# Four changes to a four-layer kernel: a loop in layer 1's attention, layer 1's experts turned a pair later, the order of VectorE in layer 2, and layer 3's scatter paced by its scores

## What was changed

Layer 1's attention runs its first seven groups as a loop of the sequencer on PE, ACT and DVE. In layer 1's experts `h` is turned two pairs after its gate product and the last product comes three pairs after it; the copy of the turned `h` goes from DVE to ACT, DVE makes `h` one pair later, and blocks arrive 8 at a time in 2 buffers where they arrived 4 at a time in 3. In layer 2 DVE takes the reciprocal of the running sums in two halves, behind the logits and the weights `wt`, where it was one instruction ahead of the logits; PE's `turn_out` goes ahead of both v projections, and ACT's and POOL's orders are shifted to match. In layer 3 POOL issues two stores after each block of scores, where it issued all 32 in a row.

```diff
@@ -652,7 +652,7 @@
             scores(0, 0, first=True)
-            for g in range(GROUPS - 1):
+            with pe.Fori(0, GROUPS - 1) as g:
                 scores(g, 1)
                 values(g, 0)
                 scores(g + 1, 0)
@@ -683,7 +683,7 @@
             key_rows(0, 1)
             act.wait_ge(ones, 1)
             value_rows(0, 0)
-            for g in range(GROUPS - 1):
+            with act.Fori(0, GROUPS - 1) as g:
                 weights(g, 0)
                 key_rows(g + 1, 0)
                 value_rows(g, 1)
@@ -718,7 +718,7 @@
                 dve.wait_ge(tile_done, n + 1)
             mask(0, 0)
-            for g in range(GROUPS - 1):
+            with dve.Fori(0, GROUPS - 1) as g:
                 mask(g, 1)
                 finish(g, 0)
                 mask(g + 1, 0)
@@ -842,7 +842,7 @@
     FILL = {n: k for k, n in enumerate("s q k v0 v1 g0 g1 kt et rt hv".split())}
     taken_by = ("s_clipped", "q_copied", "k_copied", "v_copied", "v_copied", "gate_ready", "gate_ready",
                 "k_tok_ready", "e_tok_ready", "r_tok_ready", "hv_step")
-    per_unit = {"v_copied": 2, "gate_ready": 2, "hv_step": 3, "v_ready": 2, "g_ready": 2, "tanh_ready": 2}
+    per_unit = {"v_copied": 2, "gate_ready": 2, "hv_step": 3, "v_ready": 2, "g_ready": 2, "tanh_ready": 2, "r_ready": 2}
     def bank(name):
         return ring[FILL[name] % 3]
@@ -895,6 +895,11 @@
                 pool.wait_ge(s["ex_ready"], u + 1)
                 pool.wait_ge(s["r_tok_ready"], u + 1)
                 pool.tensor_tensor(wt[:], ex[:], r_tok[:, k % 2], ALU.mult).then_inc(s["er_ready"], 1)
+                if u and split_in(0, (u - 1) % PER) and not ((u - 1) % PER == 5 and last_round(u - 1)):
+                    before = (u - 1) % PER
+
+                    pool.wait_ge(s["wt_ready"], u + 1)
+                    rest_of_weights(split_in(0, before)[0], u - 1 + 2 * B - before % B)
                 pool.wait_ge(s["ms_step"], 2 * (u + 1))
                 pool.tensor_tensor(rstd[:], ms[:], core.consts[:, C_HALF:C_HALF + 8], ALU.pow
@@ -905,8 +910,6 @@
                                    gate[:, k % 2].rearrange("t c (h v) -> t c h v", h=2),
                                    rstd[:].rearrange("t (h c) -> t c h", h=2).unsqueeze(3).to_broadcast(
                                        [P, NCH, 2, DV]), ALU.mult).then_inc(s["gr_ready"], 1)
-                if split_in(0, k) and not (k == 5 and last_round(u)):
-                    rest_of_weights(split_in(0, k)[0], u + 2 * B - k % B)
             rounds(pool, unit)
@@ -962,7 +965,7 @@
             def turn(fill, src, need, done, u):
                 ring_free(fill, u)
-                pe.wait_ge(s[need], u + 1)
+                pe.wait_ge(s[need], per_unit.get(need, 1) * (u + 1))
                 for t in range(NCH):
                     ins = pe.transpose(bank(fill)[:, t * P:(t + 1) * P], src[:, t * P:(t + 1) * P], core.ident)
                 ins.then_inc(s[done], 1)
@@ -1086,10 +1089,9 @@
                 chunk_sums(u, k)
                 project("s k q")
                 ok(u, k)
-                project("v0")
                 if not first:
                     turn_out(u - 1)
-                project("v1")
+                project("v0 v1")
                 if not first:
                     emit(u - 1, (k - 1) % PER)
@@ -1149,14 +1151,14 @@
                 if not last:
                     project_e(n, kn)
                     project_q(n, kn)
-                    project_v(n, kn, 0)
                 if not first:
                     emit(u - 1)
                 if not last:
-                    project_v(n, kn, 1)
+                    project_v(n, kn, 0)
                 act.wait_ge(s["logit_step"], 3 * (u + 1))
                 act.activation(ex[:], lg[:], ACT.Exp).then_inc(s["ex_ready"], 1)
                 if not last:
+                    project_v(n, kn, 1)
                     project_g(n, kn, 0)
                 copy("w_turned", u + 1, wT[:], pc[:], "wT_ready")
                 if not last:
@@ -1196,8 +1198,11 @@
                 dve.wait_ge(s["e_ready"], u + 1)
                 dve.tensor_tensor_scan(rT[:], ones[:], eT[:, k % 2], 0.0, ALU.mult, ALU.add).then_inc(s["c_ready"], 1)
+
+            def project_r(u, half):
+                cols = slice(half * (T // 2), (half + 1) * (T // 2))
                 dve.wait_ge(s["c_ready"], u + 1)
-                dve.reciprocal(rT[:], rT[:]).then_inc(s["r_ready"], 1)
+                dve.reciprocal(rT[:, cols], rT[:, cols]).then_inc(s["r_ready"], 1)
             def project_g(u, k, half):
                 c = slice(2 * half, 2 * half + 2)
@@ -1284,9 +1289,12 @@
                 dve.wait_ge(s["er_ready"], u + 1)
                 dve.tensor_tensor(heads8(wt[:]), heads8(wt[:]), den[:].unsqueeze(2).to_broadcast([P, 8, DK]),
                                   ALU.mult).then_inc(s["wt_ready"], 1)
+                if not last:
+                    project_r(n, 0)
                 if not first:
                     emit(u - 1, (k - 1) % PER)
                 if not last:
+                    project_r(n, 1)
                     project_g(n, kn, 0)
                     project_g(n, kn, 1)
                 mask("am_sums", am, "am_ready", u)
@@ -1295,6 +1303,8 @@
             project_s(0, 0)
             project_k(0, 0)
             project_c(0, 0)
+            project_r(0, 0)
+            project_r(0, 1)
             project_g(0, 0, 0)
             project_g(0, 0, 1)
             rounds(dve, unit)
@@ -2450,12 +2460,12 @@
     sem = st.sem
     spec, E, K, I, NB = r.spec, r.E, r.K, r.I, r.blocks
-    NP, CH, XR, GR, YR = NB // 2, 4, 3, 3, 3
+    NP, CH, XR, GR, HR, YR = NB // 2, 8, 2, 2, 3, 3
     CHUNKS = NB // CH
     xb = st.sb("xb", [P, XR, CH, ROW])
     xT = st.sb("xT", [P, 2, 2 * DC * P])
     gu, limits = st.sb("gu", [P, GR, 2, 2, I]), st.sb("limits", [P, 2, I])
-    silu, h, hT = st.sb("silu", [P, 2, 2, I]), st.sb("h", [P, GR, 2, I]), st.sb("hT", [P, 2, 2 * P])
+    silu, h, hT = st.sb("silu", [P, 2, 2, I]), st.sb("h", [P, HR, 2, I]), st.sb("hT", [P, 2, 2 * P])
     yb = st.sb("yb", [P, YR, 2, D])
     hits, turn, spare = st.sb("hits", [P, CH, K - 1]), st.sb("turn", [P, CH]), st.sb("spare", [P, CH])
     cwT = xb[:].rearrange("p r b c -> p (r b c)")[0:E, 0:TILES * P].rearrange("e (t q) -> e t q", q=P)
@@ -2519,7 +2529,7 @@
                 if i >= 2:
                     pe.wait_ge(s["h_copied"], i - 1)
                 for j in range(2):
-                    ins = pe.transpose(ph[:, i % 2, j * P:(j + 1) * P], h[:, i % GR, j, :], core.ident)
+                    ins = pe.transpose(ph[:, i % 2, j * P:(j + 1) * P], h[:, i % HR, j, :], core.ident)
                 ins.then_inc(s["h_turned"], 1)
             def down(i, experts):
@@ -2533,17 +2543,17 @@
             experts = {0: experts_of(0)}
             turn_x(0)
-            for i in range(NP + 2):
+            for i in range(NP + 3):
                 if i + 1 < NP:
                     turn_x(i + 1)
                 if i < NP:
                     gate_up(i, experts[i])
                 if i + 1 < NP:
                     experts[i + 1] = experts_of(i + 1)
-                if 1 <= i < NP + 1:
-                    turn_h(i - 1)
-                if 2 <= i:
-                    down(i - 2, experts.pop(i - 2))
+                if 2 <= i < NP + 2:
+                    turn_h(i - 2)
+                if 3 <= i:
+                    down(i - 3, experts.pop(i - 3))
             pe.wait_ge(s["x_copied"], NP)
@@ -2578,6 +2588,13 @@
                 act.activation(silu[:, i % 2], gu[:, i % GR, :, 0, :], ACT.Silu, scale=spec.alpha
                                ).then_inc(s["silu_ready"], 1)
+            def copy_h(i):
+                act.wait_ge(s["h_turned"], i + 1)
+                if i >= 2:
+                    act.wait_ge(s["y_ready"], i - 1)
+                act.activation(hT[:, i % 2, :], ph[:, i % 2, 0:2 * P], ACT.Copy, scale=spec.factor
+                               ).then_inc(s["h_copied"], 1)
+
             def copy_y(i):
                 act.wait_ge(s["y_ready"], i + 1)
                 if i >= YR:
@@ -2586,13 +2603,15 @@
                                ).then_inc(s["y_copied"], 1)
             copy_x(0)
-            for i in range(NP + 2):
+            for i in range(NP + 3):
                 if i + 1 < NP:
                     copy_x(i + 1)
+                if 2 <= i < NP + 2:
+                    copy_h(i - 2)
                 if i < NP:
                     glow(i)
-                if i >= 2:
-                    copy_y(i - 2)
+                if i >= 3:
+                    copy_y(i - 3)
             act.wait_ge(s["rows_found"], CHUNKS)
             for t in range(TILES):
                 act.wait_ge(s["cw_turned"], t + 1)
@@ -2639,17 +2658,10 @@
             def hide(i):
                 dve.wait_ge(s["clipped"], i + 1)
                 dve.wait_ge(s["silu_ready"], i + 1)
-                if i >= GR:
-                    dve.wait_ge(s["h_turned"], i - GR + 1)
```

(20 more changed lines are left out.)

## The computation

```python
# layer 1 attention: segments of 64, 16 heads of 16, dilation 2; q = k = v = g
scores = jnp.einsum('bnhqd,bnhkd->bnhqk', g, g) * scale
out = jnp.einsum('bnhqk,bnhkd->bnhqd', jax.nn.softmax(scores, axis=-1), g)

# layer 1 experts: E = 32, top K = 4, inner width I = 128
gate = jax.lax.ragged_dot(xt, w_gate, group_sizes) + b_gate[gid]
up = jax.lax.ragged_dot(xt, w_up, group_sizes) + b_up[gid]
gate = jnp.minimum(gate, 7.0); up = jnp.clip(up, -7.0, 7.0)
activated = (up + 1.0) * gate * jax.nn.sigmoid(1.702 * gate)
outs = jax.lax.ragged_dot(activated, w_down, group_sizes) + b_down[gid]

# layer 2 attention: 16 heads, per step of the sequence (k and v states alike)
z = jax.lax.cumlogsumexp(s, axis=2)
g = jnp.exp(jnp.concatenate([z[:, :, :1], z[:, :, :-1]], axis=2) - z); p = jnp.exp(s - z)
hk = hk * g_t[:, :, None, :] + k_t[..., None] * p_t[:, :, None, :]    # ok = q_t . hk
pvT = jax.nn.softmax(okT, axis=-1)
hv = hv * g_t[..., None] + p_t[..., None] * v_t[:, :, None, :]        # ov = pv_t . hv
o = o * rsqrt(mean(o * o) + EPS) * g_norm_weight * (g * sigmoid(g)); y = o @ Wo

# layer 3 attention: one head of width 256, causal; its experts (E = 8, top 2) come after
attn = jax.nn.softmax(jnp.where(causal[None], q @ k.T * scale, -jnp.inf), axis=-1)
out = (attn @ v) @ o_proj + residual
```

## Baseline

| | |
|---|---|
| time, median of 3 (lowest to highest) | 2462.88 us (2458.33 to 2463.78) |
| the profiled execution: its time, its span | 2467.87 us, 2466.1 us |
| busy in the span: PE, DVE, ACT, POOL | 1985.6, 1434.6, 717.7, 600.2 us |
| granted TensorE clock, mean | 0.879 |
| layer 1 attention: first and last instruction start | 271.56, 408.46 us |
| layer 1 scatter: its last store issued | 343.89 us |
| layer 1 experts: stretch of 46 pairs used below | 425 to 636 us |
| layer 2 attention: stretch of 23 to 24 units used below | 800 to 1400 us |
| layer 3 attention: first instruction, next stage's first block load | 2098.86, 2200.44 us |
| layer 3 scatter: first and last store issued | 2105.99, 2145.37 us |

### Its profile

One profiled execution on the slowest core, in us unless ns is written; L12 is line 12 of the kernel. 1 busy time (PEld: TensorE's weight loads), 2 busy tenths in 40 slices (PEclk: granted clock), 3 DMA queues, 4 the chain that ended last, 5 costly groups with the idle time before them and its releaser, 6 DMA issues. The chain is left out here.

```text
span 2466.1 us, 35248 instructions
## 1 busy us (share of the span) xinstructions
PE 1985.6 (81%) x13156; PEld 1581.8 (64%) x13156; DVE 1434.6 (58%) x3055; ACT 717.7 (29%) x1255; POOL 600.2 (24%) x557
## 2 busy tenths in 40 slices
PE   3962338888559999999999998699986994689995
PEld 2532237666348999899999998345565883466663
DVE  3257414555577777777777776466643776233334
ACT  1231112233133333333333332215533223122221
POOL 0002640444212221222222221352232001601111
PEclk8775555999679999999999999799996996799998
DMA  6506511333510000000000000000001006101113
GB/s 199 193 5 177 171 65 35 117 121 113 166 39 1 20 1 20 1 20 20 1 20 1 20 1 1 28 1 2 2 1 39 14 1 222 70 14 46 48 44 126
DMA packets 102669, 134.91 MB, mean 55 GB/s; under 512 B 12716, under 2 KB 77033, under 8 KB 101993
## 3 DMA queue, kind: packets, MB, share of 16 engines
q1 hardware_dynamic: 91368, 102.05, 13.4%
q0 software_dynamic: 11136, 30.62, 3.3%
HBM read 81.83 MB, written 50.81 MB: 54 GB/s over the span
## 5 line engine op out<-in xcount | busy, mean ns | idle before, releaser
L110 PE MATMUL a_ring<-a_w_hi,l_xnT_hi 128*128 128x256 f32 x512 | 157.7, 308 | 0.0
L110 PE MATMUL a_ring<-a_w_hi,l_xnT_lo 128*128 128x256 f32 x512 | 144.6, 282 | 0.0
L110 PE MATMUL a_ring<-a_w_lo,l_xnT_hi 128*128 128x256 f32 x512 | 144.5, 282 | 0.0
L900 POOL TENSOR_TENSOR a_rstd<-a_ms,consts 128x8 f32<-128x8 f32 x32 | 52.3, 1635 | 339.7 <-DVE a_ms L1245 339.7
L2610 POOL DMA_INDIRECT l_pairs_out<-f_yb,f_to_row x96 | 100.1, 1043 | 130.4 <-ACT f_yb L2585 111.4
L1015 PE MATMUL a_pab<-a_w_o,a_oT 128*128 128x256 f32 x512 | 120.6, 390 | 2.4 <-ACT a_oT L1145 2.4
L897 POOL TENSOR_TENSOR a_wt<-a_ex,a_r_tok 128x512 f32<-128x512 f32 x32 | 40.9, 1279 | 310.4 <-ACT a_ex L1158 310.4
L2212 POOL DMA_INDIRECT l_slots_in<-xn,f_row_of x96 | 96.2, 1002 | 64.1 <-DVE f_row_of L2415 35.2
L267 PE MATMUL n_turned<-consts,xn 128*128 128x128 f32 x128 | 23.8, 365 | 107.7 <-DVE xn L251 107.7
L1015 PEld LDWEIGHTS a_pab<-a_w_o,a_oT 128*128 128x128 f32 x512 | 99.9, 200 | 13.0 <-ACT a_oT L1145 3.2
L1200 DVE RECIPROCAL a_rT<-a_rT 128x512 f32<-128x512 f32 x32 | 107.3, 3353 | 1.1
(11 more groups left out here) (444 smaller groups left out, 5465.9 us busy)
## 6 DMA issues: line engine op xcount, KB each, us to landing
l_slots_in<-l_zeros SPq DMA_DIRECT2D x4, 3120.0 KB, 25.9
f_xb<-l_slots_in SPq DMA_DIRECT2D x24, 520.0 KB, 4.0
f_gate_up_w<-l_pairs_out SPq DMA_DIRECT2D x16, 512.0 KB, 8.8
l_slots_in<-l_zeros SPq DMA_DIRECT2D x4, 1300.0 KB, 17.1
f_xb<-l_slots_in SPq DMA_DIRECT2D x40, 130.0 KB, 2.1
f_down_w<-L_ffn_w_down_dram SPq DMA_DIRECT2D x1, 4096.0 KB
f_gate_w<-L_ffn_w_dram SPq DMA_DIRECT2D x2, 2048.0 KB, 10.3
f_up_w<-L_ffn_w_dram SPq DMA_DIRECT2D x2, 2048.0 KB, 18.6
```

Of the source, the lines that this page charges most:

```text
L110: ins = pe.matmul(out, a, b, start=start and k == 0, stop=stop and k == 2, **kw)
L900: pool.tensor_tensor(rstd[:], ms[:], core.consts[:, C_HALF:C_HALF + 8], ALU.pow).then_inc(s["rstd_ready"], 1)
```

## Forecast, written ahead of the run

Priced by stage: late instructions in layer 1's attention, PE's wait for h in its experts, PE in layer 2, a late DVE copy in layer 3. 40 + 38 + 3 + 12 = 93 us off 2463 gave 2370 us, 8 in 10 within 2340 to 2418.

## Measured

The kernel now needs 3.0% less time.

| | |
|---|---|
| before, median of 8 (lowest to highest) | 2461.26 us (2458.33 to 2463.78) |
| after, median of 8 (lowest to highest) | 2387.40 us (2380.51 to 2393.39) |
| ratio, 95% interval | 0.9700 (0.9687 to 0.9713) |
| profiled execution after: its time, its span | 2383.78 us, 2382.1 us |
| granted TensorE clock, mean | 0.887 (before 0.879) |

The account below looks back on a forecast made before the run.

Parts of the forecast that it names:

- Layer 1's experts, 38 us predicted: Layer 1 experts: turning h a pair later removes PE's 43.5 us wait over 47 pairs; 44 us less end costs, taken as 38.
- Layer 1's attention as a loop, 40 us predicted: Layer 1 attention: gaps are late instructions, which a small loaded loop body avoids; perfect loop 55 us, taken as 40.
- Layer 3's stores paced, 12 us predicted: Layer 3: stores paced by scores, in bursts of eight, recover 12 of PE's 24 us behind a late DVE copy.
- Layer 2, 3 us predicted: Layer 2: PE's wait for wt is 6.0 us over 23 units, the split reciprocal costs one fixed part; 3 us off.
- The way to slower: Layer 2: PE waits for the whole 3.35 us reciprocal in 32 units (+107 us), loop saves nothing: 2520 us; slower 0.03.
- a loop that saves nothing: Layer 1 attention: if only the loop fails, the kernel takes about 2410 us.

## Review

### Why the prediction came right in the sum, and which of its terms were wrong

The prediction was 2370 us, 93 us off, with a range of 2340 to 2418 us; it came to 2387 us, 74 us off. The main cause of the outcome is that PE no longer waits for h in layer 1's experts: with that stage alone put back, the kernel lost 39 of the 74 us (2433.8 us) and the wait returned (2.6 to 40.6 us over 46 pairs). Layer 3's paced stores gave 18 us and layer 2's order 14 us, each measured by putting it back alone and each uncertain by 5 to 7 us; the stages in the traces give 21 to 26 us and 17 us.

- **Layer 1's experts, 38 us predicted: right.** The step was that PE's wait for h, 0.93 us a pair, goes away if no other engine takes its place. None did beyond 5.4 us of new, small waits for x. The stage lost 40.1 us, of which about three quarters is idle time of PE and the rest shorter records at a clock that rose from 0.95 to 1.00. The prediction hadn't counted the clock nor these waits, so it is by some luck that its term fits within 2 us.
- **Layer 1's attention as a loop, 40 us predicted: wrong.** The step that failed reads: "I read these gaps as late instructions behind the scatter's transfers". The stage took 136.3 us before and 136.7 us as a loop, and with the loop written out again the kernel took 2388.1 us, the same. Code didn't come late: no instruction packet moved from 288 to 346 us, while the engines stood, and PE still crawled through a body that it had run before, one operation in 1.40 us. What holds the engines is the unbroken row of POOL's indirect stores, one every 1.27 us. With the same stores paced by the scores, three to a tile, the stage fell to 90.9 us and the kernel to 2342.0 us. So the most that the prediction thought could be had, 55 us, was near what there was (46 us of the stage), but the loop didn't touch what held it back.
- **Layer 3's stores paced, 12 us predicted: right in kind, too small.** PE had waited 23.7 us once behind a DVE copy. The prediction left half of it for bursts of eight stores, but beside those bursts no wait of PE of that kind is left, and the stage lost 21.3 us. With the 32 stores in a row again PE waited 27.1 us, the stage took 103.0 us against 77.1 and the kernel was 18 us slower. The same cause as in layer 1 was thus read rightly in one layer and wrongly in the other.
- **Layer 2, 3 us predicted: right in sign, mis-sized by 11 to 14 us.** The wait for wt was read from a stretch of 23 units, 6.0 us; over all 32 units it is 11.3 us, in 8 waits, and besides it PE was busy 6.1 us less. The split that the prediction charged for cost little: the halves of the reciprocal took 1.70 to 1.75 us each, the whole 3.35 us. The stage lost 16.7 us, and with layer 2 put back alone the stage took 839.9 us again and the kernel was 14 us slower. POOL's later subtraction that makes the next weights didn't do it: with that alone at its old place the wait stayed at 0.7 us. So it is the new order of DVE, the logits ahead of the 3.35 us reciprocal, or PE's and ACT's orders that go with it; that DVE's is the one is argued, not measured.
- **The way to slower** needed PE to wait for the late reciprocal in each unit (+107 us). PE's wait for the gates in front of the next turn was 0.5 us in the whole stage after as before, so the reciprocal had room where it now stands.

That the sum lies only 17 us off is partly luck, since the errors cancel in part: 40 us too much for the loop against 2, 6 to 9 and 11 to 14 us too little for the rest. For a loop that saves nothing the prediction gave 2410 us, and that is what happened; the kernel was 23 us faster than that.

Open is what stands between a dense row of indirect stores and the other engines. The row of stores is shown to be the cause twice (put back in layer 3, spaced out in layer 1). Late code is excluded by the packets: none moved during the stall in layer 1, and none from 2104 to 2150 us of the kernel before, where layer 3's row of stores ran. Where in the chip the stores meet PE, ACT and DVE wasn't tried.

### What to carry to other kernels

An idle time marked "remote" or "issue" on several engines at once, and lasting as long as another engine's row of indirect stores, can be the sign of that row, as it was here; look when the instruction packets came, and test it by spacing the stores before changing the code that stands still. Where PE fills the pair except for one wait, moving the waiting product a pair later can give nearly all of that wait, as it did here together with the copy's move to another engine. Read a rare wait over the whole stage and count how often it comes, since a part of the stage may hold half of it.

### What the runs showed of the hardware

- Beside indirect stores issued every 1.27 us, PE, ACT and DVE nearly stopped after 10 to 16 of them: a weight load or a matmul of PE started only every 1.40 us, though none had a semaphore to wait for, and ACT stood up to 41.29 us. At one store in 1.57 us, or in bursts of eight with pauses of 2.3 to 7.6 us, they kept their pace. Full DMA engines aren't the reason: they moved 332 GB/s from 270 to 283 us of the changed kernel, where PE kept its 4.69 us a tile, and 94 GB/s from 288 to 346 us, where it crawled. Layer 1's experts issue two indirect stores in each 3.65 us and PE is 95% busy.
- The scan of DVE with both inputs in SBUF took 2.69 us where it met POOL's 4.0 us subtraction and 1.21 us elsewhere. The Trainium skill (SBUF — State Buffer) states that a DVE instruction with two SBUF inputs contends with a GpSimd instruction that reads SBUF; the trace agrees. The same page states that a DMA never contends with a compute engine; here PE, ACT and DVE nearly stood beside the stores (136.7 us for the stage, 90.9 us with the stores spaced). So a row of such stores does cost the engines time, whatever the way; whether the transfers do it or POOL's issuing of them, no run tells.
- PE's granted clock in the experts was 0.95 with 43.4 us idle in 211 us, 1.00 with 9.1 us idle in 168 us, and 0.94 again when the waits were put back.
